# A gated shared expert with top-2 routed experts in float32: a written-out expert loop, another engine for the first gathers, a shorter pad list, weights in parts

**Profiler page.** The page is one execution under the profiler, slowest core; times in us unless marked ns, Lnnn a source line. Parts: engine busy times, 40 slices in busy tenths (PEclk is TensorE's granted clock), DMA queues, the critical chain, the costliest instruction groups (busy, mean ns, idle before and its releaser), DMA issues.

```text
span 1154.4 us, 15574 instructions
## 1 busy us (share of the span) xinstructions
PE 1075.8 (93%) x4976; PEld 875.0 (76%) x4977; DVE 479.2 (42%) x759; ACT 315.3 (27%) x488; POOL 232.6 (20%) x253
## 2 busy tenths in 40 slices
PE   7999899999999999999964989999998799999996
PEld 6778787888888888888843868777787587777874
DVE  5554556685333333333201134444443244444442
ACT  4332432323222222222101123333332133333331
POOL 0000000001113343433451001122311122322222
PEclk9999999999999999999986999999998899999999
DMA  4566578778765777776537059854588855546453
GB/s 166 192 201 232 209 247 274 274 256 246 241 235 185 259 258 235 258 253 232 151 128 148 0 184 275 230 104 82 82 235 254 252 122 100 82 82 101 81 83 45
DMA packets 119773, 209.86 MB, mean 182 GB/s; under 512 B 23920, under 2 KB 78320, under 8 KB 108464
## 3 DMA queue, kind: packets, MB, share of 16 engines
q1 hardware_dynamic: 55136, 142.22, 36.8%
q0 software_dynamic: 25440, 48.38, 19.9%
q10 hardware_dynamic: 39168, 18.88, 6.9%
HBM read 111.01 MB, written 98.65 MB: 182 GB/s over the span
## 4 chain that ended last, share of the span: by engine, by line
PE 54%; DMA 32%; issue 5%; DVE 3%; POOL 2%; SPq 2%; ACT 1%; ACTq 0%; POOLq 0%; DVEq 0%
DMA out<-ys,slot 15%; DMA xs_d<-xrow,sadr 11%; PE banks L486 7%; PE banks L488 7%; PE banks L487 7%; PE banks L422 6%; PE banks L423 6%; PE banks L424 5%; PE banks L436 3%; PE banks L437 3%; PE banks L438 3%; DMA we_d<-ehl 2%; PE banks L388 2%; PE banks L390 2%; PE banks L389 2%
## 5 line engine op out<-in xcount | busy, mean ns | idle before, releaser
L422 PE MATMUL banks<-xh,w13h 128*128 128x512 f32 x512 | 199.5, 390 | 1.9 <-DVE w13l L735 1.9
L423 PE MATMUL banks<-xl,w13h 128*128 128x512 f32 x512 | 199.2, 389 | 0.0
L424 PE MATMUL banks<-xh,w13l 128*128 128x512 f32 x512 | 199.2, 389 | 0.0
L1112 POOL DMA_INDIRECT out<-ys,slot x71 | 110.7, 1559 | 425.5 <-DMA out<-ys,slot 273.8
L757 DVE SCALAR_TENSOR_TENSOR gm<-sil,banks 128x512 f32<-128x512 f32 x64 | 43.9, 686 | 270.1 <-ACT sil L579 270.0
L486 PE MATMUL banks<-we,hidth 128*128 x284 | 115.9, 408 | 16.1 <-issue 13.7
L436 PE MATMUL banks<-wmh,gh 128*128 128x512 f32 x256 | 100.9, 394 | 31.2 <-DVE outst L769 29.0
L486 PE MATMUL banks<-we,xgth 128*128 x284 | 118.6, 418 | 7.2 <-issue 6.6
L579 ACT ACTIVATE sil<-banks 128x512 f32<-128x512 f32 x64 | 38.1, 595 | 316.8 <-PE banks L424 273.5
L488 PE MATMUL banks<-we,hidtl 128*128 x284 | 113.4, 399 | 0.0
L487 PE MATMUL banks<-we,hidth 128*128 x284 | 113.1, 398 | 0.0
(11 more groups left out here) (155 smaller groups left out, 1490.9 us busy)
## 6 DMA issues: line engine op xcount, KB each, us to landing
we_d<-ehl SPq DMA_DIRECT2D x32, 1024.0 KB, 6.3
we<-we_d SPq DMA_DIRECT2D x16, 2048.0 KB, 9.2
xg<-xs_d ACTq DMA_DIRECT2D x144, 128.0 KB
eraw<-expert_w SPq DMA_DIRECT2D x32, 512.0 KB, 5.8
xin<-xT SPq DMA_DIRECT2D x8, 1024.0 KB, 6.5
x1t_d<-x1t SPq DMA_DIRECT2D x8, 1024.0 KB, 8.5
xin<-x1t_d SPq DMA_DIRECT2D x8, 1024.0 KB, 9.1
x_d<-x1tok SPq DMA_DIRECT2D x32, 256.0 KB
```

The lines of the kernel that those rows point to most:

```text
L422: pe.matmul(ps[hc % 2][:, :], w_hi, xh[:, j, c, :], start=(c == 0), stop=False)
L423: pe.matmul(ps[hc % 2][:, :], w_hi, xl[:, j, c, :], start=False, stop=False)
L424: last = pe.matmul(ps[hc % 2][:, :], w_lo, xh[:, j, c, :], start=False, stop=(c == DC - 1))
L1112: pool.indirect_dma_start(out[:, :], IO(slot[:, t, 0:1], 0), ys[:, t % RING, :], None, compute_op=ALU.add).then_inc(added, 16)
```

**Starting point.**

| | before |
|---|---|
| median of 3 runs | 1156.8 us |
| the profiled execution's own time | 1156.24 us |
| its span in the trace | 1154.4 us |
| granted TensorE clock, mean | 0.977 |
| TensorE busy | 1075.8 us (93%), x4976 |
| VectorE, ScalarE, GpSimd busy | 479.2, 315.3, 232.6 us |
| pad scatters L1094 | 16, one after the other, first at 269.9 us, last at 359.9 us |
| expert matrix load L315, 2048 KB | median 9.2 us from issue to landing |
| raw expert piece load L292, 512 KB | median 5.8 us from issue to landing |

**Computes.**

```python
ys = cond * (1 / sqrt(512))
d = rsqrt(einsum('bi,io->bo', ys * ys, w0 * w0) + 1e-8)
x1 = x + einsum('bsi,io->bso', x * ys[:, None, :], w0) * d[:, None, :]     # (4, 1024, 512)
xf = x1.reshape(4096, 512)
shared = silu(xf @ w1) * (xf @ w3) @ w2
s = sigmoid(concat([xf, tf]) @ router_W)           # (4096, 8); tf: cond, repeated for each token
topk_idx = top_k(s + router_bias, 2)
gates = s_sel / (s_sel.sum(1) + 1e-9)              # s_sel: s at topk_idx
routed = sum over the 2 chosen experts e of gate * (gelu(xf @ W1e[e]) @ W2e[e])
return x1 + (shared + routed) / 3
```

**Patch.** ScalarE no longer issues the first two pairs of gathers; SyncE does, behind its own waits for the pad and row scatters, and before it loads the slot records. The pad list has 8 entries in place of 16 (PADS = (SLOTS - K * TOK) // P): the free slots are numbered without gaps, and VectorE works out the slot of each number. The matrices of the last four turns are loaded in four parts of 512 KB, each waited for before the next is issued. TensorE's loop over the routed tiles is written out in full (71 tiles), and the two table values of a tile are read into registers in the middle of the first product of the tile before, once per tile rather than once per product.

```diff
--- before.py
+++ after.py
@@ -34,6 +34,7 @@
 TURNS = TILES // RING
 PADROWS = P
 Q = 32
+PADS = (SLOTS - K * TOK) // P
 ROW = D + 2
 XB = 4
 EPS = 1e-8
...
-        padr = small("padr", [2 * E], INT32)
+        padr = small("padr", [PADS], INT32)
...
-        xs_d = nc.dram_tensor("xs_d", [SLOTS + P, ROW], FP32)
+        xs_d = nc.dram_tensor("xs_d", [SLOTS, ROW], FP32)
...
@@ -315,6 +316,14 @@
                 sp.dma_start(we[:, place, i % 2].rearrange("p a h s c n -> p (a h) (s c n)").bitcast(FP32),
                              we_d[bass.ds(e * 4 + i % 2 * 2, 2)].rearrange("h p s n -> p h (s n)").bitcast(FP32)).then_inc(we_in[i % HRING], 16)
 
+            def load_in_parts(i, e, place):
+
+                for q in range(4):
+                    sp.dma_start(we[:, bass.ds(place, 1), i % 2, q // 2, q % 2].rearrange("p a c n -> p (a c n)").bitcast(FP32),
+                                 we_d[bass.ds(e * 4 + i % 2 * 2 + q // 2, 1), :, q % 2].rearrange("a p n -> p (a n)").bitcast(FP32)).then_inc(we_in[i % HRING], 16)
+                    sp.wait_ge(we_in[i % HRING], 16 + 16 * (q + 1))
+                sp.sem_inc(weights_in, 1)
+
             def weight_loaded(i):
                 sp.wait_ge(we_in[i % HRING], 16 * (i // HRING) + 16)
                 sp.sem_inc(weights_in, 1)
@@ -330,9 +339,15 @@
                 if n < NBLK - 1:
                     store_x1(n + 1)
             weight_loaded(0)
-            sp.wait_ge(pad_out, 16 * 2 * E)
+            sp.wait_ge(xl_ready, DC * 2 * NBLK)
+            sp.wait_ge(x1_turned, DC * NBLK)
+            sp.wait_ge(pad_out, 16 * PADS)
             for b in range(XB):
                 sp.wait_ge(xrow_out[b], 16 * (K * NT // XB))
+            for j in range(RING // PAIR):
+                for g in range(P // Q):
+                    sp.dma_start(xg[g * Q:(g + 1) * Q, j * PAIR:(j + 1) * PAIR].rearrange("p t a n -> p (t a) n"),
+                                 xs_d[j * PAIR * P:(j + 1) * PAIR * P, g * P:(g + 1) * P].rearrange("(a r) d -> r a d", r=Q)).then_inc(xg_in[j], 16)
             sp.dma_start(slot[:, :, :], xs_rec).then_inc(slots_in, 16)
 
             sp.wait_ge(ab_done, HC * NBLK)
@@ -348,8 +363,7 @@
                 e, place, over = table(0, r, E - 1), table(1, r, WRING - 1), table(2, r, TILES)
                 sp.wait_ge(mm2_done, over + 1)
                 for i in (2 * r, 2 * r + 1):
-                    load_weight(i, e, bass.ds(place, 1))
-                    weight_loaded(i)
+                    load_in_parts(i, e, place)
             sp.wait_ge(pads_in, 16)
             sp.wait_ge(out_stored, 16 * NBLK)
             sp.wait_ge(added, 16 * TILES)
@@ -479,52 +493,52 @@
                     last = pe.transpose(ht_ps[k % 2][:, c * P:(c + 1) * P], hid[:, k % 2, c * P:(c + 1) * P], ident)
                 last.then_inc(th_done, 1)
 
-            def product(ps, high, low, place, m):
+            def product(ps, high, low, place, m, then=None):
 
                 for c in range(DC):
+                    if c == 2 and then:
+                        then()
                     w_hi, w_lo = (we[:, bass.ds(place, 1), m, c // 2, part, c % 2, :].rearrange("p a n -> p (a n)") for part in range(2))
                     pe.matmul(ps, high[:, c, :], w_hi, start=(c == 0), stop=False)
                     pe.matmul(ps, high[:, c, :], w_lo, start=False, stop=False)
                     last = pe.matmul(ps, low[:, c, :], w_hi, start=False, stop=(c == DC - 1))
                 return last
 
-            def expert_of(t):
-
-                return (pe.value_load(turn_of[0:1, bass.ds(t, 1)], min_val=0, max_val=E - 1),
-                        pe.value_load(place_of[0:1, bass.ds(t, 1)], min_val=0, max_val=WRING - 1))
-
-            def matmul1(t, k):
-                turn, place = expert_of(t)
+            expert_of = [None] * TILES
+
+            def look_up(t):
+
+                expert_of[t] = (pe.value_load(turn_of[0:1, t:t + 1], min_val=0, max_val=E - 1),
+                                pe.value_load(place_of[0:1, t:t + 1], min_val=0, max_val=WRING - 1))
+
+            def matmul1(t):
+                turn, place = expert_of[t]
                 pe.wait_ge(weights_in, 2 * turn + 1)
                 pe.wait_ge(xgt_done, t + 1 + 2)
                 pe.wait_ge(hid_done, t + 1)
-                product(h_ps[k % 2][:, :], xgth[:, k % 2], xgtl[:, k % 2], place, 0).then_inc(mm1_done, 1)
-
-            def matmul2(t, k):
-                turn, place = expert_of(t)
+                product(h_ps[t % 2][:, :], xgth[:, t % 2], xgtl[:, t % 2], place, 0,
+                        (lambda: look_up(t + 1)) if t + 1 < TILES else None).then_inc(mm1_done, 1)
+
+            def matmul2(t):
+                turn, place = expert_of[t]
                 pe.wait_ge(weights_in, 2 * turn + 2)
                 pe.wait_ge(hidt_done, t + 1 + 2)
                 pe.wait_ge(ys_done, t + 1)
-                product(y_ps[k % 2][:, :], hidth[:, k % 2], hidtl[:, k % 2], place, 1).then_inc(mm2_done, 1)
+                product(y_ps[t % 2][:, :], hidth[:, t % 2], hidtl[:, t % 2], place, 1).then_inc(mm2_done, 1)
 
             pe.wait_ge(tables_done, 3)
             pe.wait_ge(gm_done, HC * NBLK - 1 + 2)
+            look_up(0)
             down(NBLK - 1, HC - 1)
             pe.wait_ge(gm_done, HC * NBLK + 2)
-            matmul1(0, 0)
+            matmul1(0)
             transpose_h(0, 0)
             pe.wait_ge(o_done, SUB * NBLK)
-            with pe.Fori(0, TURNS) as i:
-                for k in range(1, RING + 1):
-                    t = RING * i + k
-                    matmul1(t, k)
-                    matmul2(t - 1, k - 1)
-                    transpose_h(t, k)
-            for t in range(RING * TURNS + 1, TILES):
-                matmul1(t, t)
-                matmul2(t - 1, t - 1)
+            for t in range(1, TILES):
+                matmul1(t)
+                matmul2(t - 1)
                 transpose_h(t, t)
-            matmul2(TILES - 1, TILES - 1)
+            matmul2(TILES - 1)
 
 
         @block.scalar
@@ -628,12 +642,6 @@
                     act.dma_start(xg[g * Q:(g + 1) * Q, k % RING:k % RING + PAIR].rearrange("p t a n -> p (t a) n"),
                                   xs_d[bass.ds(t * P, PAIR * P), g * P:(g + 1) * P].rearrange("(a r) d -> r a d", r=Q)).then_inc(xg_in[j], 16)
 
-            act.wait_ge(xl_ready, DC * 2 * NBLK)
-            act.wait_ge(pad_out, 16 * 2 * E)
-            for b in range(XB):
-                act.wait_ge(xrow_out[b], 16 * (K * NT // XB))
-            load_rows(0, 0, 0)
-            load_rows(PAIR, PAIR, 0)
             block_steps(NBLK - 1, 1, None, False)
 
             def take_x(t, k):
@@ -868,21 +876,27 @@
 
             def pad_rows():
 
-                begin, upto, dummy = (pad[:, r, :] for r in range(3))
-                used = e8[:, 1, E - 1:E]
-                then(dve.tensor_copy(dummy[:, 0:1], tid[:, 0:1]))
-                then(dve.tensor_tensor(begin[:, 0:E], e8[:, 4, :], row(PING)[:, NT - 1, :], ALU.add))
-                then(dve.tensor_scalar(upto[:, 0:E], e8[:, 1, :], float(P), None, ALU.mult))
-                then(dve.tensor_scalar(upto[:, E:2 * E], cst[:, C_THR:C_THR + E], 0.0, float(SLOTS), ALU.mult, ALU.add))
-                then(dve.tensor_scalar(begin[:, E:E + 1], used, float(P), None, ALU.mult))
-                then(dve.tensor_scalar(begin[:, E:2 * E], cst[:, C_THR:C_THR + E], begin[:, E:E + 1], None, ALU.add))
-                then(dve.tensor_scalar(begin, begin, dummy[:, 0:1], None, ALU.add))
-                then(dve.tensor_tensor(upto, begin, upto, ALU.is_lt))
-                then(dve.tensor_scalar(dummy[:, 0:1], dummy[:, 0:1], float(SLOTS), None, ALU.add))
-                then(dve.tensor_scalar(begin, begin, dummy[:, 0:1], None, ALU.subtract))
-                then(dve.tensor_tensor(begin, begin, upto, ALU.mult))
-                then(dve.tensor_scalar(begin, begin, dummy[:, 0:1], None, ALU.add))
-                dve.tensor_copy(padr[:, :], begin).then_inc(pad_done, 1)
+                begin, free, sums = (pad[:, r, :] for r in range(3))
+                count = row(PING)[:, NT - 1, :]
+                place = row(PONG)[:, 0, 0:PADS]
+                grid = row(PONG).rearrange("p a b -> p (a b)")[:, E:E + PADS * (E + 1)].rearrange("p (g e) -> p g e", e=E + 1)
+                then(dve.tensor_tensor(begin[:, 0:E], e8[:, 4, :], count, ALU.add))
+                then(dve.tensor_scalar(begin[:, E:E + 1], e8[:, 1, E - 1:E], float(P), None, ALU.mult))
+                then(dve.scalar_tensor_tensor(free[:, 1:E + 1], e8[:, 0, :], float(P), count, ALU.mult, ALU.subtract))
+                then(dve.tensor_scalar(free[:, 0:1], begin[:, 0:1], 0.0, None, ALU.mult))
+                src, dst = free, sums
+                for d in (1, 2, 4, 8):
+                    dve.tensor_copy(dst[:, 0:d], src[:, 0:d])
+                    then(dve.tensor_tensor(dst[:, d:E + 1], src[:, d:E + 1], src[:, 0:E + 1 - d], ALU.add))
+                    src, dst = dst, src
```

(12 more changed lines are left out.)

**Predicted.** The prediction took TensorE, busy for 93% of the span, to bound the kernel. Gains of 28 + 2.5 + 8 + 8 = about 46.5 us gave 1110 us; 3 us taken back made 1113 us, range 1097 to 1134 us.

**After the run.** Run time went down by 4.6%.

The kernel after took 1109.68 us, the median of 4 runs (1107.79 to 1111.11). The ratio to the kernel before, run beside it, is 0.9537, 95% interval 0.9446 to 0.9628: 3.7 to 5.5% faster. The forecast was 1113 us. It was added up from 1156.8 us; the kernel before took 1163.67 us here, the median of 4 runs (1154.67 to 1171.80), so the gain is 47 us from the forecast's base and 54 us from the runs beside it, where 44 us were forecast.

The account below looks back on a forecast made before the run.

Parts of the forecast that it names:

- The hole at the last shared block: Start of the last shared block: TensorE's 28.1 us wait comes back whole, plus about 2.5 us from the lower clock behind it.
- Either alone may close this hole: Last shared block: moved gathers or the shorter pad list might each close TensorE's 28.1 us wait, so their gains don't add.
- The late matrices in parts: Routed stage, while late matrices stream in: about 16 us lost to slow output scatters; loading in parts wins half, 8 us.
- The loop written out with early lookups: TensorE's routed stage: of 20.3 us waiting for its own instruction stream, some hiding scatter waits, about 8 us is won.
- the 20.3 us marked "issue": Routed stage: TensorE's waits taken as being for nothing but its own instruction stream, some of them hiding scatter waits.
- The 3 us held back for instruction fetch and late matrices: Whole kernel: 3 us taken back for unseen costs, long code fetched under full DMA load or a matrix arriving late.
- the case of 1140 us: Late loads: parts take over 20 us per matrix, weights come late, TensorE stands still some 25 us; time about 1140 us.

**Why the prediction landed where it did.**

The main cause: two of the four parts of the change carry the gain; nothing measurable is left for the other two. With only the first gathers moved from ScalarE to SyncE the kernel took 1129.86 us beside 1158.64 (ratio 0.9761); with the late matrices in parts on top, the loop and the long pad list untouched, it took 1106.37 us beside 1152.96 (ratio 0.9597), as fast within the noise as the whole change, 1109.68 us beside 1163.67 (ratio 0.9537, interval 0.9446 to 0.9628). The forecast of 1113 us was close in part by luck: its terms for the routed stage were 8 us for the late matrices in parts and 8 us for the loop, where the parts alone brought 17 to 25 us and the loop nothing that shows.

- The hole at the last shared block, forecast to give 28.1 us and 2.5 us of clock: right, 30.6 us forecast and 28.8 us measured for this part alone (interval of the ratio 0.9682 to 0.984, or 19 to 37 us). ScalarE's gate had stood 37.2 us behind waits for the row scatters, VectorE's output addition behind the gate, TensorE 28.1 us behind that; with the gathers on SyncE the gates go on every 8.16 us.
- "Either alone may close this hole", said of the moved gathers and the shorter pad list: right for the gathers, wrong for the pad list. With the short list alone the kernel took 1153.32 us beside 1158.64 (interval 0.993 to 1.0004), and 20.6 us of the hole stayed. Half the pads let GpSimd start the row scatters 39 us earlier, but it then waited 21.9 us for the last shared rows to reach DRAM and finished only 5 us earlier. The step that failed read the length of a chain without asking what feeds its last link.
- The late matrices in parts, forecast 8 us as half of 16 us: mis-sized. Put back whole in the kernel after, they cost 17.2 us by the medians (1126.86 us), some 25 us by the ratios, and 18.9 us in the routed stage of the traces. Left out altogether, they gave 18.5 us more (1091.17 us). So late loads cost that kernel about 36 us whole and 18.5 us in parts: the half was right, the 16 us was not. I had counted TensorE's missing matmuls in 880 to 920 us of the kernel before, where four tiles were held. But what the loads stretch is the chain of output scatters, from about 5.6 us each to about 10 us (whole) or 6.3 us (in parts). With whole loads put back eight scatters took 79.3 us, where eight at 5.6 us take 44.8: 34.5 us more, nearly the whole cost. TensorE was then held for six tiles, 64.0 us in place of 35.6. The same shows with TensorE's loop kept: there the parts brought 23.5 us on top of the moved gathers. Why fewer tiles were held in the kernel before is not settled, nor is whether the smaller size of a part or the wait behind it does the work, as the two were never taken apart.

  The Trainium skill's page "DMA: Bandwidth & Descriptors", section "Queues, rings and completion order", says that each DMA engine takes turns between the queues that have work, a packet at a time. The traces show shares that such turns would allow: over the whole late loads of the kernel before (840 to 930 us) SyncE's queue took 51.8% of the engines' time and the scatters' queue 19.0%; over the partial ones of the kernel after (808 to 976 us) they took 31.8% and 30.3%. The order of packets within an engine no run here shows, so turn-taking as the reason for the slower scatters is argued and not shown.
- The loop written out with early lookups, forecast 8 us: wrong, it gave nothing that shows (1108.32 us with the loop put back, ratio 0.9602; 1109.68 us without, ratio 0.9537, the intervals overlapping; from the last gate of the shared expert to the last output scatter 451.3 against 453.2 us in the traces). The ratios alone would leave room for some 8 us. TensorE did gain, its last product came 9.5 us earlier, but 66 of 71 output scatters start only when the one before has landed, and the gain became tail: 23.4 us from the last ys to the end, where the looped form has about 10 us. The step that failed took TensorE's waits for time that comes back whole, where a second chain ends within a few us of it; the rows of the kernel before told of that chain (VectorE waiting 47.5 us for the scatters). It also read the 20.3 us marked "issue" as waits for TensorE's own instruction stream; the mark says only that no releaser shows. They go with the whole late loads and not with the loop: 21.9 us in the written-out kernel with whole loads, 8.1 us in the looped kernel with loads in parts.
- The 3 us held back for instruction fetch and late matrices: not needed. The long code shows 37 packets and 0.61 MB in the instruction queue against 17 and 0.28 MB, and TensorE's waits without a shown releaser are 5.9 us in the routed stage. The Trainium skill's page "Runtime: NRT & Kernel Launch", section "Instruction fetch mechanics", says that straight code is fetched ahead in 16 KiB blocks, mostly hidden; these rows agree, with 20 more packets for 0.33 MB more and no long wait. No wait for a late matrix shows either, so the case of 1140 us did not come about, though the eight matrices took 168 us to arrive in place of some 80 us.

**What to carry to other kernels.**

Look for waits that one engine's queue holds for somebody else's work: moving eight transfers to a queue with nothing urgent behind them won 28.8 us with no work saved. Before counting idle time of the busiest engine as gain, take the chain that runs beside it, here one scatter behind the other at 5.6 us against a tile of 5.9 to 6.1 us: what lengthened that chain cost nearly in full here, and what sped the engine beyond it ended up as a tail. The bulk load beside these scatters was cheaper in parts with a wait between, as its data wasn't needed soon.

**What the runs showed of the hardware.**

Eight loads of 2048 KB, each issued when the one before had landed, landed in 8.9 us each (kernel before, 840 to 930 us) and stretched an accumulating scatter of 128 rows of 2 KB from about 5.6 us to about 10 us, start to start. The same bytes in 32 loads of 512 KB, each waited for, landed in 4.8 us each, with the scatters at 6.3 us. The bytes took 168 us instead of about 80 us, yet the total cost to the kernel was about half (18.5 against about 36 us).

Looping four tiles on TensorE cost 0.8 us in the turn measured (24.56 against 23.74 us). It lay between one turn and the next (6.3 to 7.1 us from tile to tile, against 5.93 us); the two table values read before each product within a turn cost nothing that shows.
